# A graph-attention layer on one core: node phase in two passes with e_dst in the table's rows, gathers of a chunk in a row on one semaphore

## Chip, cores and metric

The kernel runs on one core of one Trainium2 chip. The metric is the device time of one execution in microseconds (us); a kernel is run several times and the median is compared. Matmuls run on PE (its weight loads are shown as PEld), elementwise work on DVE, activations on ACT. POOL issues the indirect transfers (gathers), SP the other transfers.

## What is computed

One layer of a graph network with 6,250 nodes, 100,000 edges sorted by destination, 128 features and 4 heads of 32. Nodes are normalised, passed through a ReLU and projected; each edge gets two attention logits per head, one from its source node and one from its own features, both with the destination's term e_dst, and two softmaxes over the edges of a destination weight the messages.

```python
h = jnp.maximum(_layernorm(x, axis=-1), 0.0)
h_src = (X @ W_src.T).reshape(n, H, D);  h_dst = (X @ W_dst.T).reshape(n, H, D)
e_src = jnp.einsum('nhd,hd->nh', h_src, attn_src)
e_dst = jnp.einsum('nhd,hd->nh', h_dst, attn_dst)
a = _edge_softmax(_leaky_relu(e_src[src] + e_dst[dst]), dst, n)
h_neigh = jax.ops.segment_sum(a[:, :, None] * h_src[src], dst, num_segments=n)
h_edge = (X_edge @ W_edge.T).reshape(-1, H, D)
e_edge = jnp.einsum('ehd,hd->eh', h_edge, attn_edge)
a2 = _edge_softmax(_leaky_relu(e_edge + e_dst[dst]), dst, n)
h_edge_agg = jax.ops.segment_sum(a2[:, :, None] * h_edge, dst, num_segments=n)
x = x + h_dst + h_neigh + h_edge_agg
```

## The kernel before

There are two phases. The **node phase** works on 49 tiles of 128 nodes in 7 groups of 7 (`NGRP`). For a group DVE takes statistics (`bn_stats`, `bn_aggr`, L763 to L769), ACT the square root (L647), DVE the reciprocal and the seven normalised tiles (L791, L795). Per tile PE transposes (L495), ACT applies the ReLU (L664), PE multiplies with both node weights at once into 264 columns (L504), and ACT copies 136 of them into `rows_out` (L674) and 128 into `h_dst` (L676). In `rows_out` a node has its 128 values of h_src, 4 of e_src (together `ROW`, 132 columns) and 4 of e_dst (`NROW`, 136). POOL splits e_dst of a group into three bf16 parts, so that a product with bf16 factors keeps its precision (L420, L424), and adds h_dst to x (L428). SP stores, per group, the table's rows (`table`, L316), the parts (`edst`, L318), and x + h_dst of the group before twice: as `base` (L309) and into `out` (L311), where it is what nodes without edges keep.

The **edge phase** works on 49 chunks of 2,048 edges, 16 tiles of 128 edges each. POOL gathers one row of `table` for each edge of a tile: 16 indirect transfers per chunk (L446), 784 in all. Their destination `rows` has three buffers (`BUFS`), so the gathers of chunk c wait for the messages of chunk c-3 (`msg_ready`). The first gather waits for all of `table`:

```python
            g_.wait_ge(S["table_out"], 16 * groups)
```

Each gather has its own semaphore of 16 (`gather_sem[t]`), and before each one stands a wait for the gather 8 before it, carried by an instruction of POOL's sequencer that does nothing (L445):

```python
                    if t >= LAG:
                        confirm(c, t - LAG)
                    elif not (isinstance(c, int) and c == 0):
                        confirm(c - 1, TILES - LAG + t)
                    g_.nop(nofuse=True)
```

Since edges are sorted by destination, half a chunk touches a window of 128 nodes. SP loads, two chunks ahead, a window of `edst` (L281) and later one of `base`. PE transposes the one-hot matrices that DVE makes (L841, L516), projects the edges' features (L529) and spreads e_dst to the edges (L530, which waits for the window). DVE then waits for all gathers of the chunk and adds up the logits (L901 to L906), PE transposes them (L543), and DVE runs segmented maximum scans (L912, L913, L939, L940), with PE and ACT between. DVE multiplies the messages (L963, L966), PE sums them by destination (L575, L585), and two chunks later DVE divides and adds the base (L864 to L882), and SP writes the window to `out` (L345). DVE also prepares the marks of the next chunk (L848, L851). The order on each engine is written by hand in `step`, and each waits on semaphores alone. Between the phases DVE prepares marks for all chunks once (L808 to L836), among them `any_order`, which would start a slower general path for unsorted edges.

## Time and profile before

| | |
|---|---|
| Time, median of 3 runs | 1087.06 us (1083.92, 1087.06, 1087.87) |
| The profiled execution's own time | 1083.98 us |
| Its span in the trace | 1082.2 us |
| Granted PE clock, mean | 0.934 |
| PE busy | 918.2 us (85%) |
| DVE busy | 772.0 us (71%) |
| POOL busy | 766.9 us (71%) |
| ACT busy | 344.4 us (32%) |
| Moved by DMA | 142.42 MB, mean 132 GB/s |

Busy time is the sum of an engine's instructions in the trace; the span runs from the first to the last event of the execution. The profile is of one execution. Timeline rows show an instruction's start and duration in microseconds from the start of the span, and in brackets how long the engine sat idle before it and what ended that; SPq and POOLq are the sequencers that issue transfers.

### The profile page before, as it was taken

How to read it: one execution, taken by the hardware profiler on the slowest of the kernel's cores; microseconds unless marked ns; L12 is line 12 of the kernel's file. 1: busy time of each engine (PE TensorE's matmuls, PEld its weight loads, DVE VectorE, ACT ScalarE, POOL GpSimd, SP SyncE). 2: the span in 40 equal slices, each digit the busy share in tenths (PEclk: the TensorE clock that was granted, in tenths of full speed). 3: DMA queues.
4: the chain of work that ended last, by engine and by line, in shares of the span. 5: the costliest groups of instructions: out<-in, count | busy, mean ns of one | idle time of the engine just before them, and what ended most of it. 6: DMA issues, size and time to landing. Idle time of an engine off the chain costs nothing.

```text
span 1082.2 us, 22466 instructions
## 1 busy us (share of the span) xinstructions
PE 918.2 (85%) x5450; PEld 750.7 (69%) x5450; DVE 772.0 (71%) x1958; ACT 344.4 (32%) x847; POOL 766.9 (71%) x834
## 2 busy tenths in 40 slices
PE   6744898899898998988898898988888988988986
PEld 4434677677677776777786776777776767867764
DVE  6834577677777776786786776777867866867755
ACT  5712233233233233332332332332332322323320
POOL 2557777777777777777777777777777777777760
PEclk9966999999999899998999999999999998999998
DMA  9994345445445454454454454454444544544420
GB/s 290 219 186 114 105 118 161 113 119 157 111 131 145 111 142 134 114 158 116 116 160 112 116 161 110 119 158 111 136 140 111 148 129 113 154 121 115 117 58 15
DMA packets 119196, 142.42 MB, mean 132 GB/s; under 512 B 46336, under 2 KB 98944, under 8 KB 112896
## 3 DMA queue, kind: packets, MB, share of 16 engines
q1 hardware_dynamic: 93648, 89.07, 27.7%
q0 software_dynamic: 25088, 53.04, 20.8%
q8 instruction: 10, 0.16, 0.1%
q14 instruction: 18, 0.15, 0.0%
q10 hardware_dynamic: 432, 0.00, 0.0%
HBM read 125.59 MB, written 16.44 MB: 131 GB/s over the span
## 4 chain that ended last, share of the span: by engine, by line
issue 47%; DMA 21%; POOL 18%; SPq 5%; PE 4%; DVE 3%; POOLq 1%; DVEq 0%; ACT 0%
DMA rows<-table,idx 20%; POOL rows L446 18%; PE agg_ps L575 2%; SPq L318 1%; SPq L311 1%; SPq L316 1%; DVE msg L966 1%; DMA table<-hot_memory 1%; SPq L283 1%; SPq L309 1%; PE turn_ps L516 0%; PE agg_ps L585 0%; POOLq L445 0%; DVE scan_ps L901 0%; DVE wt_ps L912 0%
## 5 line engine op out<-in xcount | busy, mean ns | idle before, releaser
L446 POOL DMA_INDIRECT rows<-table,idx x784 | 741.2, 945 | 248.6 <-issue 207.3
L575 PE MATMUL agg_ps<-msg,hot_memory 128*128 128x264 f32 x1568 | 428.3, 414 | 0.3 <-DVE msg L966 0.3
L575 PEld LDWEIGHTS agg_ps<-msg,hot_memory 128*128 128x128 f32 x1568 | 299.8, 204 | 45.1 <-DVE msg L966 0.8
L529 PE MATMUL proj_ps<-w_edge_t,xe 128*128 128x132 f32 x1568 | 276.2, 313 | 0.9 <-DMA window<-edst 0.9
L529 PEld LDWEIGHTS proj_ps<-w_edge_t,xe 128*128 128x128 f32 x1568 | 244.2, 194 | 14.2 <-ACT turned L684 1.2
L684 ACT ACTIVATE turned<-turn_ps 128x512 bf16<-128x512 f32 x196 | 117.0, 597 | 422.6 <-PE turn_ps L516 419.2
L691 ACT ACTIVATE he<-proj_ps 128x432 f32<-128x432 f32 (+1 forms) x294 | 138.8, 489 | 109.6 <-PE proj_ps L530 108.2
L901 DVE TENSOR_REDUCE scan_ps<-he 128x64 f32<-128x192 f32 x49 | 18.6, 380 | 175.5 <-DMA rows<-table,idx 175.5
L516 PE MATMUL turn_ps<-ident,hot_memory 128*128 128x128 f32 x784 | 131.3, 293 | 12.2 <-DVE hot_memory L841 12.2
L530 PE MATMUL proj_ps<-window,turned 128*128 128x12 bf16 x784 | 134.8, 172 | 0.0
L841 DVE TENSOR_TENSOR hot_memory<-wt_ps,rel 128x1024 f32<-128x1024 f32 x98 | 119.0, 1217 | 10.6 <-DMA table<-hot_memory 10.6
L966 DVE TENSOR_TENSOR msg<-he,wt_ps 128x1024 f32<-128x1024 f32 x98 | 119.0, 1214 | 0.0
L963 DVE TENSOR_TENSOR msg<-rows,wt_ps 128x1024 f32<-128x1024 f32 x98 | 118.6, 1210 | 0.0
L516 PEld LDWEIGHTS turn_ps<-ident,hot_memory 128*128 128x128 f32 x784 | 93.2, 149 | 24.4 <-DVE hot_memory L841 12.5
L543 PE MATMUL scan_ps<-ident,z 128*128 128x128 f32 x49 | 17.3, 352 | 100.2 <-DVE z L906 100.1
L543 PEld LDWEIGHTS scan_ps<-ident,z 128*128 128x128 f32 x49 | 7.1, 146 | 120.3 <-DVE z L906 120.3
L713 ACT ACTIVATE agg_sb<-agg_ps 128x264 f32<-128x264 f32 x98 | 37.4, 382 | 136.2 <-PE agg_ps L585 131.3
L530 PEld LDWEIGHTS proj_ps<-window,turned 128*128 128x128 bf16 x784 | 77.4, 99 | 0.0
L585 PE MATMUL agg_ps<-carry_in,carry_hot 128*128 128x264 f32 x98 | 37.4, 471 | 0.0
L912 DVE TENSOR_TENSOR_SCAN wt_ps<-keep,scan_ps 128x128 f32<-128x128 f32 x49 | 21.0, 428 | 21.8 <-PE scan_ps L543 21.8
L549 PEld LDWEIGHTS scan_ps<-ends,group_sel 128*8 128x8 f32 x98 | 4.8, 89 | 42.9 <-DVE ends L915 42.9
L504 PE MATMUL proj_ps<-w_node,ht 128*128 128x264 f32 x98 | 34.2, 440 | 0.4 <-ACT ht L664 0.2
(107 smaller groups left out, 768.8 us busy)
## 6 DMA issues: line engine op xcount, KB each, us to landing
xe<-edge SPq DMA_DIRECT2D x49, 1024.0 KB
rows<-table,idx POOLq DMA_INDIRECT x784, 2.5
runs<-dst_runs SPq DMA_DIRECT2D x49, 192.0 KB
base_rows<-base SPq DMA_DIRECT2D x98, 64.0 KB
out<-result SPq DMA_DIRECT2D x98, 64.0 KB
table<-hot_memory SPq DMA_DIRECT2D x7, 462.0 KB, 8.4
base<-xn SPq DMA_DIRECT2D x7, 448.0 KB, 6.5
out<-xn SPq DMA_DIRECT2D x7, 448.0 KB, 6.5
```

Of the source, the lines that this page charges most:

```text
L446: g_.indirect_dma_start(out=rows[:, q, t, :], out_offset=None, in_=table[:, :], in_offset=bass.IndirectOffsetOnAxis(ap=idx[:, q, t:t + 1], ...
L516: last = pe.transpose(turn_ps[m % 2][:, j * P:(j + 1) * P], hot[:, q, 4 * m + j, :], ident[:, :])
L529: pe.matmul(proj_ps[n % 2][:, o:o + ROW], xe[:, q, t, :], w_edge_t[:, :], start=True, stop=True)
L530: last = pe.matmul(proj_ps[n % 2][:, o + ROW:o + HROW], turned[:, t, :], window[:, q, t // HALF, :], start=True, stop=True)
L575: pe.matmul(agg_ps[s][:, 0:G * GC], hot[:, q, t, :], msg[:, t, :, :].rearrange("p g k -> p (g k)"), start=(t == s * HALF), stop=False)
L585: pe.matmul(agg_ps[s][:, 0:G * GC], carry_hot[:, s, :], carry, start=False, stop=True).then_inc(S["agg_done"], 1)
L684: act.activation(turned[:, 4 * m:4 * m + 4, :], turn_ps[m % 2][:, :].rearrange("p (a f) -> p a f", a=4), ACT.Copy).then_inc(S["turned_out" ...
L691: act.activation(he[:, q, packs[n][0]:packs[n][-1] + 1, :], proj_ps[n % 2][:, 0:len(packs[n]) * HROW].rearrange("p (a f) -> p a f", f=HROW ...
L713: act.activation(agg_sb[:, s, :], agg_ps[s][:, 0:G * GC], ACT.Copy).then_inc(S["agg_out"], 1)
L841: v.tensor_tensor(hot[:, q, s * HALF:(s + 1) * HALF, :], bc(steps_ps, 1, HALF), bc(rel[:, bass.ds((2 * c + s) * HALF, HALF)], 2, P), ALU.i ...
L963: v.tensor_tensor(msg[:, a:b, 0:HEADS, 0:DH], rows[:, q, a:b, 0:P].rearrange("p t (h k) -> p t h k", k=DH), w[:, :, 0:HEADS, :].to_broadca ...
L966: v.tensor_tensor(msg[:, a:b, HEADS:G, 0:DH], he[:, q, a:b, 0:P].rearrange("p t (h k) -> p t h k", k=DH), w[:, :, HEADS:G, :].to_broadcast ...
```

## The change

- **Two passes.** The node phase goes in 13 quads of 4 tiles (`QUAD`; the last has one). The first pass makes only the table: DVE takes statistics and subtracts the mean of two tiles of a quad, POOL of the other two; the division by the standard deviation moves behind the projection, as the scale of ACT's copy (`node_rows`). PE multiplies with 136 columns, two tiles to a bank in four banks. The second pass (`node_base`) multiplies the kept `ht` with W_dst and lets DVE scale and add it to x, after the marks. The stores of `base` and `out` come behind it, in four pieces instead of seven.
- **e_dst in the table.** A row of `table` has 136 values (544 bytes) instead of 132 (528), and 128 rows of zeros are added at its end. The tensor `edst`, its stores and POOL's split are gone. A window of e_dst is loaded out of the table's rows as fp32 (`load_windows`), and DVE splits it per chunk with two small subtractions (`window_parts`) right behind z, one chunk ahead; the bf16 parts are the upper halves of the fp32 words. PE's projection waits for these.
- **x in seven parts** on seven semaphores, instead of three.
- **SP's order.** The loads of chunk 0 are issued behind the tenth quad's rows, those of chunks 1 and 2 behind the whole table.
- **Gathers.** `LAG`, its waits and the instructions that carried them are gone; a chunk's 16 gathers stand in a row and count on one semaphore per buffer, and DVE waits for all of them at once. The last chunk, whose last two tiles hold only padding, gathers 14 tiles.

```diff
-    table = nc.dram_tensor("table", (node_tiles * P, ROW), F32, kind="Internal").ap()
-    edst = nc.dram_tensor("edst", (wide, PARTS * HEADS), BF16, kind="Internal").ap()
+    table = nc.dram_tensor("table", (wide, NROW), F32, kind="Internal").ap()
...
-        gather_sem = [sem(f"gather{k}") for k in range(TILES)]
+        gather_sem = [sem(f"gather{q}") for q in range(BUFS)]
...
+        def gathers(c):
+
+            return TILES if not (isinstance(c, int) and c == chunks - 1) else -(-edges // P) - (chunks - 1) * TILES
...
-                    sp.dma_start(window[:, q, s, :], edst[bass.ds(first, P), :]).then_inc(window_in[2 * q + s], 16)
+                    sp.dma_start(window[:, q, s, 0, :], table[bass.ds(first, P), ROW:NROW]).then_inc(window_in[2 * q + s], 16)
...
+            sp.dma_start(table_tiles[:, node_tiles, :], zeros[:, 0:NROW]).then_inc(S["table_out"], 16)
+            for b, some in enumerate(quad):
+                sp.wait_ge(S["node_rows"], some[-1] + 1)
+                part = bass.ds(some[0], len(some))
+                sp.dma_start(table_tiles[:, part, :], rows_out[:, part, :]).then_inc(S["table_out"], 16)
+                if b == len(quad) - 4:
+                    load(0, 0, 0)
+            sp.wait_ge(S["table_out"], 16 * (len(quad) + 1))
...
+            def center(b):
+
+                g_.wait_ge(S["node_mv"], quad[b][-1] + 1)
+                wait(g_, S["n_turned"], b - 1)
+                for t in quad[b][2:]:
+                    last = g_.tensor_scalar(normal[:, b % 2, t % QUAD, :], xn[:, t, :], moments[:, t, 0:1], None,
+                                            ALU.subtract)
+                last.then_inc(S["normed_g"], 1)
...
                 wait(g_, S["msg_ready"], 2 * (c - BUFS + 1))
-                for t in range(TILES):
-                    if t >= LAG:
-                        confirm(c, t - LAG)
-                    elif not (isinstance(c, int) and c == 0):
-                        confirm(c - 1, TILES - LAG + t)
-                    g_.nop(nofuse=True)
+                g_.nop(nofuse=True)
+                for t in range(gathers(c)):
                     g_.indirect_dma_start(out=rows[:, q, t, :], out_offset=None, in_=table[:, :],
                                           in_offset=bass.IndirectOffsetOnAxis(ap=idx[:, q, t:t + 1], axis=0)
-                                          ).then_inc(gather_sem[t], 16)
+                                          ).then_inc(gather_sem[q], 16)
...
+            def node_rows(b):
+                act.wait_ge(S["inv_ready"], b + 1)
+                for t in quad[b]:
...
+                    act.activation(rows_out[:, t, :], pair_ps[k % len(pair_ps)][:, o:o + NROW], ACT.Copy,
+                                   scale=spread[:, 2, t:t + 1]).then_inc(S["node_rows"], 1)
...
+            def window_parts(c, i, q):
+
+                for s in range(2):
+                    v.wait_ge(window_in[2 * q + s], 16 * (i + 1))
+                v.tensor_tensor(window[:, q, :, 1, :], window[:, q, :, 0, :], high[:, q, :, 0, :], ALU.subtract
+                                ).then_inc(S["parts_step"], 1)
+                v.wait_ge(S["parts_step"], c + 1)
+                v.tensor_tensor(window[:, q, :, 2, :], window[:, q, :, 1, :], high[:, q, :, 1, :], ALU.subtract
+                                ).then_inc(S["parts_ready"], 1)
...
-                for t in range(TILES):
-                    v.wait_ge(gather_sem[t], 16 * (d + 1))
+                v.wait_ge(gather_sem[q], 16 * (TILES * i + gathers(d)))
...
+                if ahead(d, i, q, 1):
+                    window_parts(*ahead(d, i, q, 1))
...
+            for b in range(len(quad)):
+                node_base(b)
+            v.wait_ge(S["table_out"], 16 * (len(quad) + 1))
+            window_parts(0, 0, 0)
```

On SP, the last group of the node phase and what follows it stood like this before:

```order
L316 DMA table<-hot_memory 128x7x132 [waits node_rows]
L318 DMA edst<-edst_parts 128x7x12 [waits split_ready]
L309 DMA base<-xn 128x7x128 [waits base_added]
L311 DMA out<-xn 128x7x128
L280 TENSOR_LOAD hm_i [waits marks_in,edst_out]
```

and now the same place is:

```order
L317 DMA table<-hot_memory 128x4x136 [waits node_rows] x10
L282 DMA idx<-src_t 128x16
L283 DMA xe<-edge 128x2048
L285 DMA runs<-dst_runs 128x384
L317 DMA table<-hot_memory 128x4x136 [waits node_rows] x2
L317 DMA table<-hot_memory 128x136 [waits node_rows]
L290 TENSOR_LOAD hm_i [waits marks_in,table_out]
```

Nothing but the table's rows (`hot_memory` holds `rows_out`) and the loads of chunk 0 is left between the quads; `base` and `out` have moved behind the wait for the table.

On DVE, between the last statistics and the first chunk, the change has this (`agg_ps` holds the second pass's products):

```order
L810 TENSOR_TENSOR rel<-dst_sb,hm_i 128x784 [waits marks_in]
...
L836 TENSOR_TENSOR unfit<-extremes 128x1 [waits line_step]
L838 TENSOR_REDUCE any_order<-wt_ps 1x1 [waits order_turned]
L1003 SCALAR_TENSOR_TENSOR xn<-agg_ps,spread,xn 128x128 [waits b_proj]
L1003 SCALAR_TENSOR_TENSOR xn<-agg_ps,spread,xn 128x128 x3
...
L861 TENSOR_TENSOR window<-window 128x2x4 [waits window_in01,window_in00,table_out]
L864 TENSOR_TENSOR window<-window 128x2x4 [waits parts_step]
L843 TENSOR_TENSOR hot_memory<-wt_ps,rel 128x1024 x4
```

The 49 additions of L1003 are new on this engine; before, the one-hot matrices (`hot_memory`) followed the marks after a wait for the table.

On POOL a chunk in the loop was, before (first half), and is now:

```order
L446 DMA rows<-table,idx 128x132 [waits idx_in1,gather8]
L446 DMA rows<-table,idx 128x132 [waits gather9]
L446 DMA rows<-table,idx 128x132 [waits gather10]
L446 DMA rows<-table,idx 128x132 [waits gather11]
L446 DMA rows<-table,idx 128x132 [waits gather12]
```

```order
L226 ISA [waits idx_in0]
L434 DMA rows<-table,idx 128x136 [waits msg_ready]
L434 DMA rows<-table,idx 128x136 x15
L226 ISA [waits idx_in1]
L434 DMA rows<-table,idx 128x136 [waits msg_ready]
L434 DMA rows<-table,idx 128x136 x15
```

The wait before each gather is gone; the waits for the indices and for the freed buffer stay, once a chunk.

## Rows read from the trace of the kernel before

**Rows 1.** The page: busy time by engine; then the chain that ended last, by engine
```profile
PE 918.2 (85%) x5450; PEld 750.7 (69%) x5450; DVE 772.0 (71%) x1958; ACT 344.4 (32%) x847; POOL 766.9 (71%) x834
...
issue 47%; DMA 21%; POOL 18%; SPq 5%; PE 4%; DVE 3%; POOLq 1%; DVEq 0%; ACT 0%
```

**Rows 2.** Timeline of POOL: the first two gathers, and one at 500 us
```profile
69.88 1.13 POOL L446 DMA_INDIRECT rows<-table,idx  x1 [9.95 <-DMA table<-hot_memory]
71.31 0.94 POOL L446 DMA_INDIRECT rows<-table,idx  x1 [0.30 <-issue]
...
501.29 0.94 POOL L446 DMA_INDIRECT rows<-table,idx  x1 [0.30 <-issue]
```

**Rows 3.** Instructions of lines L445 and L446: count, ns min/median/max, first and last start
```profile
L445 POOLq EVENT_SEMAPHORE  x777: 17/17/1562, 69.0 to 1041.4; - x195
...
L446 POOL DMA_INDIRECT rows<-table,idx x784: 940/944/1168, 69.9 to 1048.9; - x196
...
DMA to landing us min/median/max: 2.4/2.5/3.8
```

**Rows 4.** Timeline of SP's sequencer; then the chain's piece behind it (start, duration)
```profile
60.51 0.58 SPq L316 DMA_DIRECT2D table<-hot_memory  x1
...
64.70 1.61 SPq L311 DMA_DIRECT2D out<-xn  x1
...
60.51 8.46 DMA table<-hot_memory
```

**Rows 5.** Timeline of DVE and POOL, two groups of the node phase
```profile
39.12 0.20 DVE L791 RECIPROCAL spread<-spread 128x7 f32<-128x7 f32 x1 [1.00 <-ACT spread L647]
39.36 3.15 DVE L795 TENSOR_SCALAR normal<-xn,moments,spread 128x128 f32<-128x128 f32 x7
42.44 1.44 DVE L763 BATCH_NORM_STATS2 bn<-xn 128x6 f32<-128x128 f32 x7
43.80 0.55 DVE L767 BATCH_NORM_AGGREGATE moments<-bn 128x2 f32<-128x6 f32 x7
...
45.25 2.08 POOL L428 TENSOR_TENSOR xn<-xn,he 128x896 f32<-128x896 f32 x1
45.80 1.61 DVE L795 TENSOR_SCALAR normal<-xn,moments,spread 128x128 f32<-128x128 f32 x1
```

**Rows 6.** Timeline: DVE's first and last node work and marks, ACT's last node copy
```profile
5.34 1.45 DVE L763 BATCH_NORM_STATS2 bn<-xn 128x6 f32<-128x128 f32 x7 [3.01 <-DMA xn<-x]
...
8.56 1.88 DVE L795 TENSOR_SCALAR normal<-xn,moments,spread 128x128 f32<-128x128 f32 x7
...
48.88 0.96 DVE L808 TENSOR_TENSOR rel<-dst_sb,hm_i 128x784 f32<-128x784 int32 x1
...
54.97 0.27 ACT L676 ACTIVATE he<-proj_ps 128x128 f32<-128x128 f32 x1
58.12 0.28 DVE L836 TENSOR_REDUCE any_order<-wt_ps 1x1 int32<-1x128 f32 x1 [0.47 <-PE wt_ps L612]
```

**Rows 7.** Timeline of a chunk: the e_dst windows, DVE's start on the logits
```profile
483.00 1.50 SPq L281 DMA_DIRECT2D window<-edst  x2
...
491.56 0.38 DVE L901 TENSOR_REDUCE scan_ps<-he 128x64 f32<-128x192 f32 x1 [3.96 <-DMA rows<-table,idx]
...
492.36 0.29 DVE L906 SCALAR_TENSOR_TENSOR z<-z 128x128 f32<-128x128 f32 x1
...
493.22 0.43 DVE L912 TENSOR_TENSOR_SCAN wt_ps<-keep,scan_ps 128x128 f32<-128x128 f32 x1 [0.57 <-PE scan_ps L543]
```

**Rows 8.** Waits from 150 to 1000 us: total us, times, longest
```profile
PE scan_ps L543 <- DVE z L906: 80.3, 42, 2.7
```

**Rows 9.** Timeline: a gather held up beside DVE's marks; the marks at 500 us
```profile
220.03 1.17 POOL L446 DMA_INDIRECT rows<-table,idx  x1 [0.30 <-issue]
...
220.41 0.29 DVE L851 TENSOR_SCALAR keep<-same 128x256 f32<-128x256 f32 x1
...
501.57 0.41 DVE L848 TENSOR_TENSOR same<-runs 128x256 f32<-128x256 int32 x1
```

More of the change, by code:

```diff
@@ L170, in gnn_program @@
         rows_one = rows[:, 0, 0, :]
-        edst_one = window[:, 0, 0, :]
+        dst_rows_one = rows[:, 0, 1, :]
         no_peak = sb("no_peak", [P, G])
@@ L296, in load_base @@
                     sp.dma_start(base_rows[:, q, s, :], base[bass.ds(first, P), :]).then_inc(base_in[q], 16)
-            for c in range(BUFS):
-                load(c, 0, c)
             table_tiles = table.rearrange("(t p) f -> p t f", p=P)
@@ L457, in any_tile @@
                 g_.nop(nofuse=True)
-                for one, held, by in ((rows_one, table, src_one), (edst_one, edst, dst_one),
+                for one, held, by in ((rows_one, table, src_one), (dst_rows_one, table, dst_one),
                                       (peak_old[:, :], peaks, dst_one), (sums_old, sums, dst_one)):
@@ L486, in _ @@
             last.then_inc(S["w_turned"], 1)
-            def node_group(g, i, q):
-                pe.wait_ge(S["normed_ready"], g + 1)
-                for j in range(NGRP):
-                    n = g * NGRP + j
-                    b = (q * NGRP + j) % 2
-                    wait(pe, S["ht_ready"], n - 1)
-                    pe.transpose(turn_ps[b][:, 0:P], normal[:, q, j, :], ident[:, :]).then_inc(S["n_turned"], 1)
-                    if not (isinstance(g, int) and g == 0 and j == 0):
-                        node_project(n - 1, 1 - b)
@@ new lines, in node_project @@
+            def node_project(b):
+                pe.wait_ge(S["ht_ready"], b + 1)
+                for k in (2 * b, 2 * b + 1):
+                    if k >= len(pairs):
+                        break
+                    wait(pe, S["node_rows"], 2 * (k - len(pair_ps)) + 2)
+                    for t in pairs[k]:
+                        o = (t % 2) * 2 * P
+                        last = pe.matmul(pair_ps[k % len(pair_ps)][:, o:o + NROW], ht[:, t, :], w_node[:, 0:NROW],
+                                         start=True, stop=True)
+                    last.then_inc(S["n_proj"], 1)
@@ new lines, in node_base @@
+            def node_base(b):
+                if b == 0:
+                    pe.wait_ge(S["node_rows"], node_tiles)
+                wait(pe, S["base_added"], b - 1)
+                for t in quad[b]:
+                    o = (t % QUAD) * P
+                    last = pe.matmul(agg_ps[b % 2][:, o:o + P], ht[:, t, :], w_node[:, NROW:2 * ROW], start=True, stop=True)
+                last.then_inc(S["b_proj"], 1)
+            node_turn(0)
+            for b in range(1, len(quad)):
+                node_turn(b)
+                if b == 1:
+                    pe.wait_ge(S["w_ready"], 1)
+                node_project(b - 1)
@@ L984, in step, with node_base @@
                     one_hot(*ahead(c, i, q, 2), 1)
-            v.wait_ge(S["table_out"], 16 * groups)
-            v.wait_ge(S["split_ready"], groups)
+            def node_base(b):
+                v.wait_ge(S["b_proj"], b + 1)
+                for t in quad[b]:
+                    o = (t % QUAD) * P
+                    last = v.scalar_tensor_tensor(out=xn[:, t, :], in0=agg_ps[b % 2][:, o:o + P], scalar=spread[:, 2, t:t + 1],
+                                                  in1=xn[:, t, :], op0=ALU.mult, op1=ALU.add)
+                last.then_inc(S["base_added"], 1)
+            for b in range(len(quad)):
+                node_base(b)
+            v.wait_ge(S["table_out"], 16 * (len(quad) + 1))
+            window_parts(0, 0, 0)
             for c in range(2):
```

248 lines of the change are left out of this document (111 added, 137 removed).

## The prediction

> **What bounds the kernel now.** I read the page first. No engine is full: PE 85%, DVE and POOL 71%; but the chain that ended last runs through POOL, its gathers and "issue" for nine tenths of the span [rows 1]. So the second view is POOL's timeline. A gather takes 0.94 us, then 0.30 us show nothing, then the next one starts; so it is at the first gathers and at 500 us [rows 2]. From the first start, 69.88, to the last, 1048.87, there are 783 steps: 1.250 us each [rows 2, 3]. The execution is therefore 69.9 us of node phase, 784 gathers of 1.25 us (979.0 us), and 33.3 us from the last gather's start to the end of the span. Each part can be changed alone.
>
> Is the 1.25 us POOL's generation of descriptors, or the wait and empty instruction before each gather? The last L445 starts at 1041.4, the last gather at 1048.9 [rows 3]: the sequencer had everything done six gathers ahead (7.5 / 1.25) and was then idle. A gather lands 2.4 to 3.8 us after its issue [rows 3], so a wait for the gather 8 before, 10 us old, is fulfilled long before POOL needs it; it only keeps the sequencer from running further ahead. The L445s themselves take 17 ns at the median [rows 3]. Hence **the step belongs to the generation, and the 0.30 us too**.
>
> The third view is SP's timeline in the node phase. ACT's last node copy ends at 55.2 [rows 6], but the last table store is issued only at 60.5, since SP works off the parts, base and out of earlier groups, and it lands 8.46 us later, queued behind them. What comes behind it, to 66.3, only gates the windows [rows 4].
>
> **The change, part by part.**
>
> *Gathers in a row.* By the above it removes nothing from the step: 0. The bounds: the whole of 0.30 us gone, or a step that grows; both are rivals below. The 16 extra bytes of e_dst do not change the number of rows described, 128 each; I take the step as 1.25.
>
> *The last chunk gathers 14 tiles:* 2 x 1.25 = **-2.5 us**, on the path. The 33.3 us behind the last gather stay: their instructions are the same, and no window is split for a chunk after the last.
>
> *The first pass.* It ends when the whole table has landed. DVE sets its pace. Before, a group of 7 tiles took 45.80 - 39.36 = 6.44 us, 0.92 a tile [rows 5]. Of it the normalising took 3.15 us, of which 1.27 were lost beside POOL's addition: the first such instruction took 1.61 us and ended with POOL's (45.25 + 2.08), while undisturbed seven take 1.88 [rows 5, 6]; 1.00 was a wait for ACT's root. Now DVE does per quad: 4 statistics, 4 x 0.194 (42.44 to 43.80 for 7) = 0.78; 4 aggregates and the addition, 0.6; two tiles centred, 2 x 0.27 = 0.54, with 0.3 lost where POOL's two are under way (estimate: POOL's 2.08 us for 896 columns, scaled to 128); the reciprocal 0.24, whose root was taken a quad before, so no wait. Sum 2.4 us, 0.60 a tile. Twelve quads 28.8, the single tile 1.0, the setup between first statistics and first normalised tile 1.2 (the 3.22 us from 5.34 to 8.56 less the statistics [rows 6]): from 5.34 that is 36.3. ACT and PE have less per tile than before (one ReLU for 4 tiles, 136 columns instead of 264), so they follow. Behind DVE, which turned to the marks at 48.88, 7 tiles needed until 55.24, 6.4 us [rows 6], 0.9 a tile; now at most the last five are left, 1 to 4.5 us: 2.4, since the first four overlap. Issue 0.6 [rows 4]. Landing: between 2.4 (a gather's) and 8.46 (the queued store's [rows 4]); the queue ahead is now only table rows and chunk 0's loads, issued three quads earlier: 3.8. Then 0.9 from the sequencer's release (69.0) to the first gather (69.88) [rows 2, 3]. Together **44.0** instead of 69.88: **-25.9 us**. Bounds: without POOL's interference and with a landing of 2.4, 39; with the landing of 8.46, 49.
>
> *x in seven parts:* DVE waits for x only once, 3.01 us at the start [rows 6]; the first part grows from 7 to 8 tiles. Nothing.
>
> *The second pass* is off the path as long as POOL does not wait. DVE: marks, 48.88 to 58.40 = 9.5 us [rows 6], then 49 additions of 128 columns out of PSUM, nearest row z's 0.29 [rows 7]: 14 us. So from 37: marks to 46.5, additions to 61, one-hot matrices (4.6) to 66; then PE's front of chunk 0, and its logits at about 75. Its gathers have landed at 44 + 20 + 2.4 = 66. So computing starts 9 us behind. POOL needs messages first for chunk 3's gathers, at 104; chunk 0's messages end 15 us after its logits begin, at 90. 14 us to spare. Computing catches up: PE waits 80.3 / 42 = 1.9 us a chunk for z [rows 8], so a chunk could go in 20.0 - 1.9 = 18.1. After some five chunks the gathers lead again. If these were not to spare, each microsecond would count.
>
> *DVE marks beside the first gathers.* POOL's generation can be held up by DVE: at 220.03 a gather took 1.17 us, with L851 inside it [rows 9], 0.23 more. The marks' long two-input instructions should be over by 43; **+0.5** (0 to 3.8).
>
> *Split per chunk:* two subtractions of 8 columns, 0.2 us each, behind z. PE's transpose of z leaves DVE 0.57 us there, and DVE idles 3.96 us later for gathers [rows 7]: hidden. If that slack were gone, 48 x 0.4 = 19 us.
>
> *base and out* (49 tiles of 64 KB twice, 6.3 MB) now move beside the first gathers. Their queue ends near 68, and SP's next duty, chunk 3's loads, waits for chunk 1 anyway: 0.
>
> Sum: 25.9 + 2.5 - 0.5 = 27.9 less. Against the profiled execution's own 1083.98 (span 1082.2) this is 1056.1. The median of the runs shown is 3.1 above that execution, by which it would be 1059.2. I say **1058**.
>
> **Rivals.**
>
> *A. The gathers come faster.* If the 0.30 us fell away with the empty instruction, POOL's chunk took 15.1 us and computing bound it at 18.1: logits of chunk 0 at 75, 48 chunks to 944, and 29 us to the end (the 33.3 less 4 for the last gather's issue and landing), 973 in the span, **975**. Anything between is possible. Against it: the sequencer is six gathers ahead, and the first gathers, which wait for nothing, keep the same step [rows 2, 3]. 6%. The Trainium skill ("DMA: Bandwidth & Descriptors", Where the ~2 us actually goes) puts about 50 ns of sequencer dispatch into each such DMA; a dispatch saved 784 times would give 39 us, some 1017, but only if it were serial, which the lead of six contradicts.
>
> *B. The first pass keeps its old pace.* At 0.92 us a tile, because DVE and POOL now hold each other up in every quad instead of every group, 49 tiles take 45 us, not 30: first gather at 59, **1073** by the median. For: the 1.61 us instruction [rows 5]. Against: POOL's pieces are a seventh as long. 10%.
>
> *C. DVE's new instructions hold up gathers.* The two subtractions fall into POOL's generation in every chunk. Price: 0.2 each, and 0.23 where L851 is pushed into a gather's first half [rows 9]; 48 x 0.4 = 19 us gives **1077**, with 0.23 more 1088, no gain. Against: L848, two inputs and 0.41 us, lies inside the gather of 501.29 without lengthening it [rows 2, 9]. 7%. The Trainium skill ("GPSIMD Engine Reference", Specifications) names DVE instructions with two SBUF inputs among those that contend with POOL's port; by that rule each subtraction counts in full. L848 speaks against it here.
>
> *D. The window comes late; slower than before.* DVE now waits for the next chunk's window right behind z, and behind that wait stand the scans, the messages, and with them POOL's buffer. The load is 128 pieces of 16 bytes out of rows of 544 instead of a contiguous 3 KB. It is issued by 484.5 and wanted at 492.7 [rows 7]: 8 us, and DVE's 4 us of idleness behind them. It decides beyond a landing of 12 us; each microsecond more costs 48. At 13 us: 1058 + 48 = **1106**. Against: the gathers' rows, as scattered, land in at most 3.8 us [rows 3]. 3%.
>
> *E. It doesn't do what it says:* the table's stores are issued late although base, out and parts are gone, because SP stands behind x's and the marks' transfers. Even at the old 60.5 the store, with nothing behind 8.46 us of queue, would save only the share of the landing: first gather at 65, **1079**. Against: before, SP was late by work that has now moved. 2%.
>
> **How the numbers follow.** Forecast 72%: its bounds are 39 and 49 for the first gather, 0 to 3.8 for the marks, and 3.1 for which run one compares with: 1050 to 1066. Adding B's 1073 less a little, and room below for a gather step shortened by 0.01 us, the range is 1046 to 1072. It leaves out most of A, C and D and part of B, under 20%. A measurement of this kernel can tell about 0.5% (5.4 us) from no change. Faster by more than that: forecast, A, B, E and most of C, 0.92; within it: the upper part of C, 0.04; slower: D and the worst of C, 0.04.
>
> **What would show it.** Right: a gather step of 1.25 us, first start near 44, last one 1.25 x 781 later near 1020, and 33 us behind it; DVE at 2.4 us a quad; DVE still idle for gathers before L912 in most chunks, and not in the first few. Wrong: a step under 1.2 (A); quads of 3.7 us (B); gathers of over 1 us beside L861 (C); DVE idle before L861 (D).

## The result and the profile after

The changed kernel takes **1052.99 us** (median of 4 runs, 1050.38 to 1054.68) beside 1085.49 for the kernel before on the same chip (4 runs, 1083.17 to 1087.87): ratio 0.9698, 95% interval 0.9666 to 0.9731. It is faster by 32.5 us. Its profiled execution took 1052.57, of which the span is 1050.7.

The three parts into which the prediction cut the span:

| us | before | after | forecast |
|---|---|---|---|
| start of the first gather | 69.88 | 39.75 | 44.0 |
| first to last gather's start | 979.0 (783 steps) | 979.1 (781 steps) | 976.5, and 0.5 for the marks |
| behind the last gather's start | 33.3 | 31.9 | 33.3 |
| span | 1082.2 | 1050.7 | 1054.3 |

Views of the profile after that answer to [rows 1 to 3]: the page's busy times and its chain by engine; POOL's timeline at the first two gathers; the instructions of the gathers' line (count, ns min/median/max, first and last start); the same for L912, DVE's first look at a chunk's logits.

```profile
PE 912.0 (87%) x5548; PEld 758.1 (72%) x5548; DVE 782.9 (75%) x2092; ACT 333.5 (32%) x768; POOL 758.1 (72%) x814
...
POOL 68%; issue 23%; PE 3%; ACT 2%; DVE 2%; DMA 1%; POOLq 0%; SPq 0%; ACTq 0%
```

```profile
39.75 1.16 POOL L434 DMA_INDIRECT rows<-table,idx  x1 [11.68 <-DMA table<-hot_memory]
41.21 0.94 POOL L434 DMA_INDIRECT rows<-table,idx  x1 [0.30 <-issue]
...
L434 POOL DMA_INDIRECT rows<-table,idx x782: 940/944/1297, 39.7 to 1018.8; - x196
...
L912 DVE TENSOR_REDUCE scan_ps<-he x49: 379/380/387, 66.7 to 1023.0; 128x64 f32<-128x192 f32 x49
```

Issue, DMA and POOL held 86% of the chain before and hold 92% now; what was booked as issue and DMA is now mostly booked as POOL, since no wait stands between the gathers any more. The time of a gather is the same: it takes 0.94 us with 0.30 behind it, as before: removing the wait, the empty instruction and 15 of 16 semaphores a chunk took nothing off. 783 steps took 978.99 us before and 781 take 979.06 now. At the old 1.250 us, 781 steps would have taken 976.5: the 2.5 us that two gathers fewer should save came back as 2.6 us of longer steps.

Now the first pass, on DVE and POOL. One whole quad on DVE (18.61 to 20.36), POOL's two tiles in it, DVE's last tile, its turn to the marks, and ACT's last copy of a table row:

```profile
18.61 0.84 DVE L770 BATCH_NORM_STATS2 bn<-xn 128x6 f32<-128x128 f32 x4
19.37 0.36 DVE L773 BATCH_NORM_AGGREGATE moments<-bn 128x2 f32<-128x6 f32 x4
19.77 0.17 DVE L776 TENSOR_SCALAR spread<-moments 128x4 f32<-128x4 f32 x1
19.84 0.51 DVE L779 TENSOR_SCALAR normal<-xn,moments 128x128 f32<-128x128 f32 x2
20.27 0.17 DVE L786 RECIPROCAL spread<-spread 128x4 f32<-128x4 f32 x1
20.36 0.84 DVE L770 BATCH_NORM_STATS2 bn<-xn 128x6 f32<-128x128 f32 x4
...
19.82 1.26 POOL L418 TENSOR_SCALAR normal<-xn,moments 128x128 f32<-128x128 f32 x2 [0.48 <-DVE moments L773]
...
27.92 0.28 DVE L779 TENSOR_SCALAR normal<-xn,moments 128x128 f32<-128x128 f32 x1
...
29.63 0.95 DVE L810 TENSOR_TENSOR rel<-dst_sb,hm_i 128x784 f32<-128x784 int32 x1
...
31.62 0.44 ACT L676 ACTIVATE hot_memory<-proj_ps,spread 128x136 f32<-128x136 f32 x1
```

A quad takes 1.75 us, not 2.4. DVE's two centred tiles (0.51) and POOL's two (1.26) lie beside each other in time, and DVE loses nothing by it. DVE is through at 28.20, where 36.3 was forecast. But ACT's last copy ends at 32.06, 3.9 us behind DVE, and the table lands later still. SP's sequencer, and the last store's piece of the chain (start, duration):

```profile
29.27 0.51 SPq L282 DMA_DIRECT2D idx<-src_t  x1
29.82 0.45 SPq L283 DMA_DIRECT2D xe<-edge  x1
...
30.83 1.98 SPq L317 DMA_DIRECT2D table<-hot_memory  x3
...
32.27 6.54 DMA table<-hot_memory
```

6.54 us of landing where 3.8 was forecast: chunk 0's edge features (1 MB, issued at 29.8) lie in the queue ahead of the last three stores.

### The profile page after: what moved, and what is told of

Read it like the earlier page. It is cut to its first block, busy times and chain, and to the rows that moved or that the text cites. A ratio compares the mean times of both kernels' runs of the same rounds, so it can differ in the third digit from the quotient of the medians.

```text
span 1050.7 us, 21406 instructions
## 1 busy us (share of the span) xinstructions
PE 912.0 (87%) x5548; PEld 758.1 (72%) x5548; DVE 782.9 (75%) x2092; ACT 333.5 (32%) x768; POOL 758.1 (72%) x814
## 4 chain that ended last, share of the span: by engine, by line
POOL 68%; issue 23%; PE 3%; ACT 2%; DVE 2%; DMA 1%; POOLq 0%; SPq 0%; ACTq 0%
POOL rows L434 68%; PE agg_ps L576 1%; ACT hot_memory L676 1%; DMA table<-hot_memory 1%; PE proj_ps L530 0%; DMA xn<-x 0%; DMA rows<-table,idx 0%; ACT he L665 0%; ACT spread L651 0%; POOLq L234 0%; PE agg_ps L586 0%; DVE bn L770 0%; PE turn_ps L518 0%; POOL normal L418 0%; DVE msg L979 0%
## 5 line engine op out<-in xcount | busy, mean ns | idle before, releaser
L912 DVE TENSOR_REDUCE scan_ps<-he 128x64 f32<-128x192 f32 x49 | 18.6, 380 | 158.3 <-DMA rows<-table,idx 145.5
L975 DVE COPY msg<-wt_ps 128x64 f32<-128x64 f32 x98 | 26.4, 269 | 10.4 <-PE wt_ps L566 9.2
L947 DVE TENSOR_TENSOR start<-scan_ps,tile_mask 128x32 f32<-128x32 f32 x49 | 9.2, 188 | 32.1 <-PE scan_ps L556 31.9
```

## The experiments

Each is an edit of the changed kernel, but for the first, which edits the kernel before. In all of them the gathers' starts are read from the same rows as above. Spans and starts below are those of the profiled executions; times are medians of 4 to 12 runs where no other number is given. The kernel before had medians of 1085.06 beside the first four experiments, 1085.05 beside the next four (keep_act to dve_center), 1083.38 beside keep_late and half_rows, and 1084.83 (one run) beside half_bytes and eight_gathers.

**row_only: the gathers' row alone.** The kernel before, with one semaphore per buffer and no wait inside a chunk.

```diff
+                g_.nop(nofuse=True)
                 for t in range(TILES):
-                    if t >= LAG:
-                        confirm(c, t - LAG)
-                    elif not (isinstance(c, int) and c == 0):
-                        confirm(c - 1, TILES - LAG + t)
-                    g_.nop(nofuse=True)
...
-                                          ).then_inc(gather_sem[t], 16)
+                                          ).then_inc(gather_sem[q], 16)
```

> The kernel before with only its gathers in a row on one semaphore per buffer. Theory (the 1.25 us step is the generation of descriptors, the sequencer runs ahead anyway): no difference, ratio to before 0.998 to 1.002, step between gathers still 1.250 us, last gather starts 979 us after the first. Rival (the wait and the empty instruction cost time, and part of the 31.5 us gained comes from them): ratio below 0.995, and a step below 1.245 us.

1085.09 us, ratio 0.9993 (0.998 to 1.0006); gathers from 69.66 to 1049.95, 1.252 us a step. No difference in time. The waits were hidden behind the gathers under way, as the lead of six in [rows 3] said. (The 783 steps took 980.3 us, 1.3 more than before; keep_act shows from what.)

**all16: the two gathers put back.**

```diff
-            return TILES if not (isinstance(c, int) and c == chunks - 1) else -(-edges // P) - (chunks - 1) * TILES
+            return TILES
```

> The changed kernel with 16 gathers in the last chunk instead of 14. Theory: two gathers of 1.25 us more on the path, 2.5 us longer than the changed kernel, last gather of the span near 1021.3 instead of 1018.8. And if the two gathers were also what let the tail run at the full clock: DVE and PE wait for gathers at the last chunk as before, PE's clock falls to 0.5 again for some 6 us and the tail behind the last gather grows from 31.9 to about 33.3 us, 3.9 us in all (span near 1054.6). Rival (the shorter tail has another cause): tail stays at 31.9 less 2.5 us, span no longer than 1050.7.

1056.09 us, ratio 0.9727 (0.9711 to 0.9742); span 1054.3, first gather 40.08, last 1020.71, 33.6 us behind it. The two gathers are worth 3.1 us by the medians and 3.6 by the spans, more than 2.5. Of the 3.6, the first gather's start is 0.3, the two more steps are 1.6 (783 in 980.6, 781 in 979.1), and 1.7 lies behind the last gather's start. Stretches of 2 us, with each engine's busy time, PE's granted clock, DMA share and GB/s; first all16, where the last chunk's logits begin at 1024.78, then the changed kernel, where they begin at 1023.00:

```profile
1022.00:1024.00 2.00, 0.00 (x0) 0.00 (x0) 0.00 (x0) 0.00 (x0) 0.00 (x0) 1.00 0.45 37
1024.00:1026.00 2.00, 0.07 (x1) 0.07 (x2) 1.02 (x4) 0.00 (x0) 0.00 (x0) 0.67 0.00 0
1026.00:1028.00 2.00, 2.00 (x5) 1.21 (x5) 1.45 (x6) 0.00 (x0) 0.00 (x0) 0.50 0.00 0
1028.00:1030.00 2.00, 2.00 (x7) 1.50 (x7) 1.86 (x8) 0.00 (x0) 0.00 (x0) 0.50 0.00 0
```

```profile
1024.00:1026.00 2.00, 1.50 (x9) 0.84 (x7) 1.48 (x7) 0.00 (x0) 0.00 (x0) 1.00 0.00 0
1026.00:1028.00 2.00, 2.00 (x11) 1.45 (x9) 1.86 (x8) 0.00 (x0) 0.00 (x0) 1.00 0.00 0
```

With 16 gathers PE idles for 4.04 us, until the logits are made from the last rows; its clock falls to 0.50 (1.2 GHz), and the next 4 us hold 12 matmuls. With 14, PE still has work of the chunk before when the rows are there, the clock is 1.00 (2.4 GHz), and the same kind of stretch holds 20. The kernel before ran at 0.50 there too. PE's first matmul behind the pause in all16, then the first four aggregating matmuls behind the last logits, before and after:

```profile
1025.93 0.47 PE L544 MATMUL scan_ps<-ident,z 128*128 128x128 f32 x1 [4.04 <-DVE z L917]
```

```profile
1054.26 1.97 PE L575 MATMUL agg_ps<-msg,hot_memory 128*128 128x264 f32 x4
```

```profile
1024.32 1.06 PE L576 MATMUL agg_ps<-msg,hot_memory 128*128 128x264 f32 x4
```

**no_parts: no split.** Both subtractions of a chunk are gone; two of the three parts of the window stay zero, so e_dst enters with its leading part only. PE waits for the windows themselves.

```diff
-                if ahead(d, i, q, 1):
-                    window_parts(*ahead(d, i, q, 1))
```

> The changed kernel without the two subtractions per chunk on DVE (the second and third bf16 part of e_dst stay zero, so e_dst has bf16 precision on the edges). Theory (they shift DVE's marks into the sensitive half of a gather): gathers of over 1 us beside L853 become fewer, and first to last gather shrinks from 979.06 us for 781 steps to about 976.5 (1.2503 each), 2.6 us less. Rival (the hold-ups come from where the whole chunk falls relative to the gathers, whatever stands in it): 979 us within 0.5. Second rival (the subtractions themselves hold up POOL, 0.2 us each): it would shrink below 976.

1051.95 us, ratio 0.9686 (0.9671 to 0.9702); 781 steps in 977.45 us (40.96 to 1018.41). This lies between what the two sides expected of the steps, and 1.0 us of median is within the scatter. Against the changed kernel's 979.1 the split costs at most some 1.6 us of steps in all, 0.03 a chunk, not the 0.4 of rival C. Whether it costs anything the run can't tell: base_first, which has the split, takes 977.6.

**base_first: the second pass kept ahead of the gathers.**

```diff
             g_.wait_ge(S["table_out"], 16 * (len(quad) + 1))
+            g_.wait_ge(S["base_added"], len(quad))
```

> The changed kernel, but POOL's first gather also waits for the second pass (base_added) to be over. Theory (the start of the gathers carries the whole gain): first gather at 56.6 instead of 39.75 (the last addition ends at 55.95, plus 0.9 us), 16.9 us longer, span 1067.6. Rival (computing limits the first chunks, so that a later start is partly absorbed): less than 14 us longer.

1069.04 us (2 runs), ratio 0.9848 (0.9824 to 0.9872); first gather 57.34, last 1034.92, span 1065.9. The start moves by 17.6 us and the span by 15.2: the start's microseconds come out at the end nearly one for one. Of the difference of 2.4, 1.5 lies in the steps (977.6) and 0.9 in the tail (31.0). About half of the whole gain of 31.5 us of span is thus the second pass's move behind the gathers' start. The other 16.3 are nearly all 12.5 of a faster first pass (69.88 to 57.34) and the last chunk, which all16 puts at 3.6.

**keep_act: one of the two marks instructions to ACT.** `keep`, DVE's single-input instruction behind `same`, becomes an ACT instruction of 0.42 us; `same` waits for it a chunk later.

```diff
-                v.tensor_scalar(keep[:, :, :], same[:, :, :], -0.5, 2 * BIG, ALU.add, ALU.mult
-                                ).then_inc(S["keep_ready"], 1)
...
+                act.activation(keep[:, :, :], same[:, :, :], ACT.Copy, bias=-BIG, scale=2 * BIG
+                               ).then_inc(S["keep_ready"], 1)
```

> The changed kernel with the second instruction of the marks (same to keep, L853 on DVE) on ACT instead, as an activation with scale and bias; the same values. Theory (of DVE's instructions only this one, SBUF to SBUF with one input, holds up the generation of descriptors): no gather step over 1.3 us is left except beside other instructions of its kind, first to last gather 781 x 1.249 = 975.5 instead of 979.1 us, span 3.6 us shorter (1047.1). Rival (the two-input instruction L850 before it, or the copy L975 behind it, is what holds gathers up): as many long steps as before, 978 to 980 us.

1050.46 us, ratio 0.9684 (0.9671 to 0.9697); gathers from 39.72 to 1016.61, 976.9 us, 2.2 less. In the changed kernel 18 of the 781 steps are over 1.285 us and the longest is 1.60; ten were before, the longest 1.47. Here ten are left, the first gather's among them. (row_only has 12 and no_parts 9, so the count moves by a few from kernel to kernel.) POOL and DVE in the changed kernel, then here:

```profile
291.66 1.30 POOL L434 DMA_INDIRECT rows<-table,idx  x1 [0.30 <-issue]
...
489.95 0.94 POOL L434 DMA_INDIRECT rows<-table,idx  x1 [0.31 <-issue]
...
291.73 0.41 DVE L850 TENSOR_TENSOR same<-runs 128x256 f32<-128x256 int32 x1
292.17 0.29 DVE L853 TENSOR_SCALAR keep<-same 128x256 f32<-128x256 f32 x1
...
490.28 0.41 DVE L850 TENSOR_TENSOR same<-runs 128x256 f32<-128x256 int32 x1
490.72 0.29 DVE L853 TENSOR_SCALAR keep<-same 128x256 f32<-128x256 f32 x1
```

```profile
829.74 1.23 POOL L434 DMA_INDIRECT rows<-table,idx  x1 [0.30 <-issue]
...
829.74 0.40 DVE L859 TENSOR_TENSOR same<-runs 128x256 f32<-128x256 int32 x1
```

I had held the single-input instruction alone to be what holds gathers up, since [rows 9] shows the two-input one inside an undisturbed gather. That fell: at 829.74 `same` is alone and costs 0.29.

The traces tell what decides, though no run placed a mark on purpose to try it. A gather is held up by a mark that is under way about 0.1 us after the gather's start, and until that mark ends: its extra time is the mark's end, counted from the gather's start, less 0.12 (end at 0.40, 0.29 more, at 829.74; end at 0.48, 0.36 more, at 291.66, so that `keep` behind it added nothing). A mark that begins later, from 0.12 behind the start on, costs that gather nothing (0.33 behind it at 490.28).

So in the changed kernel `same` held up 14 gathers by 3.6 us in all, `keep` only three by 0.2. Here `same` holds up nine by 1.7. What was gained is therefore not `keep`'s own cost but mostly that `same` meets a gather's start less often, a matter of where the chunks fall: row_only, with no edit of the marks, went from 3 such gathers to 12, and base_first, whose chunks do the same work as the changed kernel's, has 10 and steps of 977.6 in all.

The undisturbed mark of [rows 9], at 501.57, began 0.28 behind its gather's start. And the gather held up at 220.03 had this beside it:

```profile
219.97 0.41 DVE L848 TENSOR_TENSOR same<-runs 128x256 f32<-128x256 int32 x1
```

**load0_late: chunk 0's x and runs behind the table.**

```diff
                 if b == len(quad) - 4:
-                    load(0, 0, 0)
+                    sp.dma_start(idx[:, 0, :], src_t[:, bass.ds(0, TILES)]).then_inc(idx_in[0], 16)
```

and x and runs of chunk 0 right behind chunk 0's windows.

> The changed kernel with chunk 0's edge features and runs (1.2 MB) loaded behind the table instead of three quads before its end; its indices stay. Theory (they stand in the queue ahead of the table's last stores, which land 6.1 us after the issue of the last one instead of the median 4.0): first gather 2 us earlier, at 37.7, span 2 us shorter, since chunk 0 is computed only from 57 us on. Rival (the landing is the writes' own time): first gather within 0.5 us of 39.75.

1048.31 us, ratio 0.9658 (0.9645 to 0.9671); first gather 35.54, last 1014.26, span 1045.5. The first gather moved by 4.2 us, twice what I expected. Landing of the last stores (KB each, median us), in the changed kernel and here:

```profile
table<-hot_memory SPq DMA_DIRECT2D x3, 272.0 KB, 6.3
table<-hot_memory SPq DMA_DIRECT2D x1, 68.0 KB, 6.5
```

```profile
table<-hot_memory SPq DMA_DIRECT2D x3, 272.0 KB, 2.4
table<-hot_memory SPq DMA_DIRECT2D x1, 68.0 KB, 2.4
```

The last store lands 4.1 us sooner after its issue and the first gather starts 4.2 sooner: the loads ahead of it were the whole delay.

**x3: x in three parts.** They hold 8, 8 and 33 tiles; before they held 7, 7 and 35.

```diff
-        x_parts = [range(t, min(t + 2 * QUAD, node_tiles)) for t in range(0, node_tiles, 2 * QUAD)]
+        x_parts = [range(0, 8), range(8, 16), range(16, node_tiles)]
```

> The changed kernel with x in three parts (8, 8 and 33 tiles) instead of seven. Theory of the prediction (the parts bring nothing): first gather within 0.7 us of 39.75, span within 1 us. Rival (now that DVE needs 1.75 us a quad, it would wait for the 2.1 MB of the last part, wanted at 11.6 us): DVE idle 1 to 3 us before its fifth quad, first gather up to 3 us later.

1054.06 us, ratio 0.9715 (0.9701 to 0.9728); first gather 42.63, 2.9 later. DVE here, at its fifth quad, and in the changed kernel at the same quad:

```profile
13.29 0.17 DVE L786 RECIPROCAL spread<-spread 128x4 f32<-128x4 f32 x1
16.30 0.87 DVE L770 BATCH_NORM_STATS2 bn<-xn 128x6 f32<-128x128 f32 x4 [2.84 <-DMA xn<-x]
```

```profile
13.38 0.83 DVE L770 BATCH_NORM_STATS2 bn<-xn 128x6 f32<-128x128 f32 x4
```

A wait for x, of 2.84 us, which the kernel before did not have at its 0.92 us a tile. The parts were costed at nothing; they carry 2.9 us.

**dve_center: DVE centres all four tiles, POOL none** (and PE waits for DVE alone).

```diff
-            for b, some in enumerate(quad):
-                if len(some) > 2:
-                    center(b)
...
-                for t in some[:2]:
+                for t in some:
```

> The changed kernel with all four tiles of a quad centred on DVE, none on POOL. Theory (DVE sets the pace of the first pass): a quad takes 1.75 + 0.5 = 2.25 us on DVE, 6 us more over twelve quads; ACT's lag of 3.9 us behind DVE shrinks to some 2.5, so first gather 4.7 us later, at 44.4. Rival (ACT sets the pace, its copies and ReLU take 1.6 to 1.75 us a quad): first gather less than 2 us later.

1054.94 us (4 runs), ratio 0.9724 (0.9709 to 0.9738); first gather 42.98, 3.2 later. DVE's quad takes 2.10 us (19.03 to 21.13), 0.36 more, with the four centred tiles now one group:

```profile
19.03 0.84 DVE L765 BATCH_NORM_STATS2 bn<-xn 128x6 f32<-128x128 f32 x4
...
20.26 0.87 DVE L774 TENSOR_SCALAR normal<-xn,moments 128x128 f32<-128x128 f32 x4
...
21.13 0.84 DVE L765 BATCH_NORM_STATS2 bn<-xn 128x6 f32<-128x128 f32 x4
...
35.20 0.45 ACT L671 ACTIVATE hot_memory<-proj_ps,spread 128x136 f32<-128x136 f32 x1
```

Twelve quads make 4.3; ACT's last copy ends at 35.65, 3.6 later, as it has less to catch up. So DVE sets the pace of the first pass, and three quarters of these 4.3 us reach the first gather. It sets it by little: in the changed kernel ACT, working without a pause, needs 1.60 us a quad (its copies begin at 17.66, 19.26 and 20.86), so a DVE much faster than its 1.75 would have to wait for ACT.

**keep_late: the two that helped, together.**

> The changed kernel with two edits together: ACT makes the marks keep, and chunk 0's loads of x and runs stand behind the last table rows in SP's order, with only its indices ahead. Theory: the two gains lie in different stretches and add up. First gather at 35.5 us (35.54 with the loads late alone, 39.72 with the marks on ACT alone), 781 steps in 976.9 us (as with the marks on ACT alone), 31.9 behind the last gather: span near 1044.4, median near 1046, 0.4% below the late loads alone would be 1044. Rival: the step's gain was chance of one execution (the late loads alone took 978.7, the changed kernel 979.1); then 781 steps take 978 to 979 again and the median is that of the late loads alone, 1048.

1046.19 us (5 runs), ratio 0.9663 (0.9643 to 0.9682); first gather 35.51, last 1012.37, span 1044.4. In the profiled execution both gains are there, the start's 4.2 and the steps' 2.2 (976.9). Its ratio is that of load0_late (0.9658), with intervals that overlap: that the marks' 2 us can be seen in the time stays unsettled. Against the changed kernel the late loads gain some 4 us, 0.4%, by the medians and ratios of both kernels; the intervals just touch, while the first gather's 4.2 us is plain in both profiles.

**half_rows: 64 rows a gather.** From chunk 3 on a gather takes the rows of partitions 0 to 63 only; the others keep old rows.

```diff
+                m = P if isinstance(c, int) and c < BUFS else P // 2
...
-                    g_.indirect_dma_start(out=rows[:, q, t, :], out_offset=None, in_=table[:, :],
-                                          in_offset=bass.IndirectOffsetOnAxis(ap=idx[:, q, t:t + 1], axis=0)
+                    g_.indirect_dma_start(out=rows[0:m, q, t, :], out_offset=None, in_=table[:, :],
+                                          in_offset=bass.IndirectOffsetOnAxis(ap=idx[0:m, q, t:t + 1], axis=0)
```

> The changed kernel, in which each gather from chunk 3 on fetches the rows of 64 of its 128 edges only; the other 64 partitions keep the rows of chunks 0 to 2, so their messages are wrong, while all computing stays. Theory (the step is POOL's generation of descriptors, by the row): the step falls towards half, to 0.6 to 0.8 us, gathers stop binding, and computing does at the 18.1 us a chunk that the prediction had for it: chunk 0's logits at 67, 48 chunks 869, about 29 behind: span 965, and DVE no longer waits for gathers. Rival (the step is a fixed cost of each instruction or of its dispatch): the step stays at 1.2 to 1.25 us and the span at 1040 to 1050. Between them: step near 0.95, 16 steps in 15.2, computing binds all the same.

1019.91 us (2 runs), ratio 0.9409 (0.9387 to 0.9431). My theory fell, the rival held. POOL at the change from 128 to 64 rows, and the gathers' line from there on:

```profile
99.13 0.94 POOL L435 DMA_INDIRECT rows<-table,idx  x1 [0.30 <-issue]
100.38 0.90 POOL L435 DMA_INDIRECT rows<-table,idx  x1 [0.30 <-issue]
...
L435 POOL DMA_INDIRECT rows<-table,idx x734: 893/899/1244, 100.4 to 985.0; - x184
```

Half the rows take 0.045 us off 0.944 and nothing off the 0.30: 0.7 ns a row. If that holds down to no rows (an estimate from these two sizes), the 128 rows make 0.09 of the 1.25 us of a step, and 1.16 belongs to the instruction.

**half_bytes: half of each row.** From chunk 3 on 272 of a row's 544 bytes for all 128 edges, the rest of each row stays old.

```diff
-                    g_.indirect_dma_start(out=rows[:, q, t, :], out_offset=None, in_=table[:, :],
+                    half = isinstance(c, int) and c < BUFS
+                    g_.indirect_dma_start(out=rows[:, q, t, :] if half else rows[:, q, t, 0:NROW // 2], out_offset=None,
+                                          in_=table[:, :],
```

> The changed kernel, in which from chunk 3 on each gather fetches only the first 272 of a row's 544 bytes for all 128 edges (what lies behind stays that of chunks 0 to 2, so messages are wrong; all computing stays). Theory (a gather's step is a fixed cost of the instruction and a little per row, nothing per byte): step 1.25 us, span 1049 to 1052 as with the changed kernel. Rival (bytes or transfers count): the step falls by as much as with half the rows, to 1.205, span 1017.

1053.52 us, one run; the gathers of 940/944 ns (least and median) start from 40.5 to 1019.2, 1.253 a step. Bytes count for nothing in the step, as 528 against 544 had suggested.

**eight_gathers: how far computing could follow.** From chunk 3 on only the even tiles are gathered, the odd ones keep old rows; all computing stays, and DVE's wait counts the gathers that are left.

```diff
-                for t in range(gathers(c)):
+                for t in range(0, gathers(c), 1 if isinstance(c, int) and c < BUFS else 2):
```

> The changed kernel, in which from chunk 3 on only the eight even tiles of a chunk are gathered (the odd ones keep the rows of chunks 0 to 2, so their messages are wrong; all computing stays). Theory: with 10 us of gathers a chunk, computing is what is left to bind, at the prediction's 18.1 us a chunk (20.0 less the 1.9 that PE waits for z): chunk 0's logits at 67, 48 chunks to 936, 29 behind it: a span of 965, and DVE waits for no gather. Rival: the 1.9 us is not all the slack there is (DVE waits another 3.3 a chunk for gathers, PE's front can move into it); computing then goes at 17 us or less, span 910 or less. The other way: computing that ran beside itself binds near 19 us, span 1005.

927.26 us, one run, span 925.1. The page's chain and the line on which DVE begins a chunk's logits:

```profile
PE 70%; DVE 22%; issue 4%; ACT 2%; DMA 1%; DVEq 0%; POOL 0%
...
L916 DVE TENSOR_REDUCE scan_ps<-he x49: 378/380/382, 68.0 to 897.3; 128x64 f32<-128x192 f32 x49
```

POOL has left the chain, and a chunk takes (897.3 - 68.0) / 48 = 17.3 us. The prediction had put the bound of computing at 18.1; the rival in this run's expectation, that PE's wait for z isn't all the slack, is nearer. PE's mean granted clock is 0.986 here, beside 0.941 in the changed kernel; how much of the 0.8 us a chunk is the clock's I did not take apart.

## Why the prediction held, point by point

*What bounds the kernel.* Right: the step did not change, and row_only shows why the gathers' row could bring nothing. One word in it was too strong, that the step belongs to the generation of descriptors. half_rows puts what goes with the number of rows at 0.7 ns each, 0.09 of 1.25 us. Nothing in the sum hung on it.

*The last chunk.* -2.5 forecast, 3.1 to 3.6 measured by all16. The term was sized by the steps alone and the tail was said to stay; it shrank by 1.4 us (1.7 against all16), as PE no longer stands idle ahead of the last chunk and keeps its clock. That the size came out near is partly luck: the steps alone gave 1.6 there.

*The first pass.* -25.9 forecast, -30.1 measured, and here two errors of size go against each other. DVE's quad was put at 2.4 and is 1.745: centring cost 0.43, not 0.84, since DVE loses nothing beside POOL's two tiles (the loss in [rows 5] stood beside a two-input addition of 896 columns, and I scaled it down to 0.3 where it is 0); aggregates and addition took 0.47, not 0.6; the reciprocal 0.09, not 0.24. With the setup that made DVE 8.1 us earlier. Behind DVE, 3.9 instead of 2.4, and the landing 6.5 instead of 3.8: chunk 0's loads were named as ahead in the queue but taken as out of the way. Together that is 4.2 of the 8.1 lost again, and the first gather came 4.25 early, the last 0.4 being issue. That the start came so near its forecast is luck to this extent. The landing's part is shown by load0_late.

*x in seven parts.* "Nothing" was wrong by 2.9 us (x3). The reason given, that DVE waited only once before, was read at the old pace. At the forecast's own 2.4 us a quad DVE would come to tile 16 at 5.34 + 1.2 + 4 x 2.4 = 16.1, and x3's third part (33 tiles, 2.1 MB) is there at 16.3: the term was right for a pace that was itself wrong, and at 1.75 it is 2.9. The sum was spared, since the pace in it assumes that x is there, as it is in seven parts.

*The second pass.* Off the path, as forecast. 49 additions, of 0.343 us instead of 0.29, ran from 40.9 to 55.9, and chunk 0's logits began at 66.7, 8 us before the forecast. The first 48 gathers never waited for it. The row of the additions and of that start:

```profile
L1003 DVE SCALAR_TENSOR_TENSOR xn<-agg_ps,spread,xn x49: 340/343/351, 40.9 to 55.6; 128x128 f32<-128x128 f32 x49
...
66.70 0.38 DVE L912 TENSOR_REDUCE scan_ps<-he 128x64 f32<-128x192 f32 x1 [5.29 <-ACT he L697]
```

*Marks.* +0.5 was given to the marks of the node phase; these were over by 39.2, before the first gather. What came instead were the chunks' own marks, +2.6 over the whole: what DVE had under way at their starts lengthened 17 gathers by 3.8 us in all (`same` 14 of them), and before 16 gathers by 1.2 (`same` 3, `keep` 6, `z` 7). The prediction put the 0.23 us of the gather at 220.03 down to L851, `keep`. It was L848: it began at 219.97 and ended 0.35 behind the gather's start, which by the 0.12 above gives the 0.23. So the argument against rival C, that L848 is harmless, was wrong as well; it is harmless only when it begins behind a gather's start. That the number depends on where the chunks fall, and on nothing else, was not tried by itself.

*The split.* Hidden, and the waits show where. From 120 to 970 us: total, times, longest.

```profile
DVE scan_ps L912 <- DMA rows<-table,idx: 137.6, 42, 4.1
PE scan_ps L544 <- DVE z L917: 81.0, 40, 2.7
DVE wt_ps L925 <- PE scan_ps L544: 2.3, 9, 0.3
```

DVE's wait for PE's transpose behind z, 0.57 a chunk in [rows 7], is down to 2.3 us in all: the two subtractions lie in it. And DVE still waits for gathers in 42 chunks.

*base and out.* Hidden too, though they fill the DMA engines. The changed kernel from 60 to 80 us (DMA share 1.05, 314 GB/s), while the gathers kept their step:

```profile
60.00:80.00 20.00, 14.29 (x95) 12.55 (x94) 11.54 (x31) 8.07 (x17) 15.14 (x16) 0.76 1.05 314
```

*The rivals.* A (faster gathers) did not come: the step is the same. If it had, more would have been won than its 973 says: computing goes at 17.3, not 18.1, so the span would have been near 68 + 48 x 17.3 + 29 = 927 (an estimate; eight_gathers has 925.1). The dispatch saving that the Trainium skill ("DMA: Bandwidth & Descriptors", Where the ~2 us actually goes) would let one hope for is contradicted by row_only. B: quads took 1.75, not 3.7. C: 0.03 a chunk at most, not 0.4. The Trainium skill's rule ("GPSIMD Engine Reference", Specifications) that DVE instructions with two SBUF inputs contend with POOL's port is borne out in part: `same`, with two inputs, holds a gather up by 0.29 at 829.74, but not when it begins behind the gather's start, and the subtractions, which also have two, cost next to nothing. The 1.21 us multiplications of the messages, whose second input is in PSUM, were under way at the starts of some 170 gathers of the changed kernel and lengthened none of them beyond 0.96. D: the windows came in time. E: the stores were issued by 32.8.

## What to carry to other kernels

Cut a serial stream into its start, its steps and its tail, and cost each by itself: here the change left the steps as they were, and nearly the whole gain is how early the first one starts. What lies in a DMA queue ahead of the last store of a phase is on the critical path even if it was issued microseconds before; load it behind. And a wait that isn't there at the old pace must be asked for again at the new one, with the old kernel's transfer times laid against the new kernel's demand.

## What the runs showed of the hardware

- An indirect gather of 128 rows takes a step of 1.25 us of POOL. Of it, 0.7 ns a row (0.09 us, measured at 64 and 128 rows) goes with the rows, and nothing with the bytes (272, 528 or 544 a row) or with the waits on its sequencer (row_only). This kernel would gain by fewer gathers far more than by smaller ones: half of the rows brought 3%, half of the instructions 12%, where computing took over.
- A DVE comparison of two SBUF inputs (`same`, 0.41 us) that is under way about 0.1 us after a gather's start holds the gather until it ends (up to 0.36 us in the changed kernel); begun from 0.12 us on, it cost that gather nothing. The 1.21 us multiplications with one input in PSUM cost nothing at either place.
- Single-input instructions of DVE and POOL on the same tiles (0.51 and 1.26 us for two tiles each) ran beside each other without loss on DVE's side (0.22 us a tile, as in dve_center without POOL).
- PE's granted clock was 0.50 right behind a pause in which it waited for the last gathers, and 1.00 where it worked through; four matmuls of the last chunk took about 2.0 us at the one and 1.1 at the other.
- 314 GB/s of stores and loads beside the gathers from 60 to 80 us left their step at 1.25 us, but for the gather of 61.18, which `keep` lengthened by 0.1.
